# A transformer layer with sliding-window attention: scores in three PSUM banks, projections in two, the low part of the maximum on GpSimd, x loaded ahead of the weights

**Trace summary.** One profiled execution on the slowest core, in us unless ns is written; L12 is line 12 of the kernel. 1 busy time (PEld: TensorE's weight loads), 2 busy tenths in 40 slices (PEclk: granted clock), 3 DMA queues, 4 the chain that ended last, 5 costly groups with the idle time before them and its releaser, 6 DMA issues.

```text
span 1691.7 us, 29134 instructions; the slowest of 8 cores (1681.3 to 1691.7 us)
## 1 busy us (share of the span) xinstructions
PE 1618.7 (96%) x11257; PEld 745.4 (44%) x11460; DVE 984.4 (58%) x1593; ACT 712.9 (42%) x1005; POOL 334.0 (20%) x374
## 2 busy tenths in 40 slices
PE   5999989999999999989999999999999999999997
PEld 3444434444444444434444444444444444444443
DVE  3677868888898978886344435345244353443223
ACT  4555666767676666667322313213122131231111
POOL 2133434444444444445100000000000000000000
PEclk8999999999999999999999999999999999999999
DMA  9813463545545421455753523423435234332102
GB/s 220 135 44 67 78 120 76 101 108 101 114 88 107 82 52 63 138 150 188 237 137 112 124 80 108 125 75 113 112 98 126 75 125 100 100 104 71 51 12 76
DMA packets 131890, 177.20 MB, mean 105 GB/s; under 512 B 68912, under 2 KB 101808, under 8 KB 128944
## 3 DMA queue, kind: packets, MB, share of 16 engines
q1 hardware_dynamic: 126096, 135.48, 29.2%
q0 software_dynamic: 5664, 39.85, 11.7%
HBM read 132.31 MB, written 67.11 MB: 118 GB/s over the span
## 4 chain that ended last, share of the span: by engine, by line
PE 87%; DVE 6%; issue 3%; ACT 2%; DMA 1%; SPq 0%; DVEq 0%; ACTq 0%
PE ps L598 26%; PE ps L579 24%; PE ps L560 11%; PE ps L551 6%; PE ps L454 5%; PE ps L516 5%; PE ps L488 4%; PE ps L499 3%; DVE neg_sb L671 2%; PE ps L531 1%; DVE neg_sb L674 1%; DMA xe_sb<-x 1%; PE ps L477 1%; ACT pT_sb L788 1%; DMA cl_sb<-ctx 1%
## 5 line engine op out<-in xcount | busy, mean ns | idle before, releaser
L579 PE MATMUL ps<-x2T_sb,w_sb 128*128 128x512 bf16 x1912 | 421.0, 379 | 4.4 <-ACT hb_sb L826 2.3
L788 ACT ACTIVATE pT_sb<-ps 128x1024 bf16<-128x1024 f32 x320 | 327.4, 1023 | 179.7 <-PE ps L499 135.1
L867 POOL TENSOR_TENSOR pT_sb<-pT_sb,masks_sb 128x512 bf16<-128x512 bf16 (+1 forms) x320 | 307.8, 962 | 458.5 <-ACT pT_sb L788 458.4
L671 DVE TENSOR_REDUCE neg_sb<-ps 128x2 f32<-128x1024 f32 (+2 forms) x256 | 304.7, 1190 | 68.6 <-PE ps L454 68.2
L579 PEld LDWEIGHTS ps<-x2T_sb,w_sb 128*128 128x128 bf16 x1952 | 190.7, 98 | 233.4 <-ACT hb_sb L826 3.3
L598 PE MATMUL ps<-w2a_sb,hb_sb 128*128 128x512 bf16 x1006 | 225.3, 379 | 0.9
L725 DVE TENSOR_TENSOR f_sb<-ps,b_sb 128x1024 f32<-128x1024 f32 x32 | 39.2, 1225 | 299.5 <-PE ps L598 299.5
L598 PEld LDWEIGHTS ps<-w2a_sb,hb_sb 128*128 128x128 bf16 x1024 | 100.3, 98 | 120.8
L454 PE MATMUL ps<-kT_sb,qT_sb 64*128 64x128 bf16 (+3 forms) x1216 | 125.1, 280 | 18.5 <-DVE neg_sb L671 16.2
L560 PE MATMUL ps<-xnT_sb,wk_sb 128*128 128x512 bf16 (+1 forms) x518 | 131.7, 378 | 6.5 <-DVE xnT_sb L663 2.4
L551 PE MATMUL ps<-wv_sb,xnT_sb 128*128 128x512 bf16 x536 | 136.2, 380 | 0.4
(11 more groups left out here) (80 smaller groups left out, 1406.2 us busy)
## 6 DMA issues: line engine op xcount, KB each, us to landing
x_sb<-x SPq DMA_DIRECT2D x62, 512.0 KB, 4.5
ctx<-cx_sb SPq DMA_DIRECT2D x64, 256.0 KB, 2.8
cl_sb<-ctx SPq DMA_DIRECT2D x32, 512.0 KB, 4.2
x<-x_sb SPq DMA_DIRECT2D x32, 512.0 KB, 5.1
xo_sb<-x SPq DMA_DIRECT2D x32, 512.0 KB, 4.0
o<-f_sb SPq DMA_DIRECT2D x32, 512.0 KB, 2.9
w1b<-w POOLq DMA_DIRECT2D x8, 1024.0 KB, 9.5
w2b<-w POOLq DMA_DIRECT2D x8, 1024.0 KB, 9.0
```

The costliest lines, as they stand in the source:

```text
L579: mm = pe.matmul(ps_h[n % 4], w1[:, ci * 1024 + e8 * 128:ci * 1024 + e8 * 128 + 128], x2T[:, e8 * 512:e8 * 512 + 512], start=(e8 == 0), st ...
L671: v.reduce_max(nb[:, 2 * p:2 * p + 2], ps_S.rearrange("p (h k) -> p h k", h=2)[:, :, 0:n], axis=AX, negate=True)._wait_ge(s_S, pair_no(u, ...
L788: a.activation(pT[u % 2][:, 1024 * p:1024 * p + 1024], ps_T, ACT.Exp)._wait_ge(s_T, pair_no(u, p)).then_inc(s_ex, 1)
L867: g.tensor_tensor(part, part, mask, op=ALU.mult)._wait_ge(s_ex, pair_no(u, p)).then_inc(s_mk, 1)
```

**Starting point.**

- time, median of 3: 1694.51 us
- the profiled execution: 1693.29 us, span of its slowest core 1691.7 us
- spans of the 8 cores: 1681.3 to 1691.7 us
- busy: TensorE, VectorE, ScalarE, GpSimd: 1618.7, 984.4, 712.9, 334.0 us
- chain that ended last: TensorE 87%, VectorE 6%, issue 3%, ScalarE 2%, DMA 1%
- of it, maxima (lines 671 and 674): 2% and 1%

**Computes.**

```python
x = x + layernorm(attention(layernorm(x)))          # 4 x 8192 tokens, E = 1024
x = x + layernorm(ffn(layernorm(x)))
# attention: 16 heads of D = 64; q = (x @ Wq.T + bq) / sqrt(64), k = x @ Wk.T + bk, v = x @ Wv.T + bv
#   query i sees the keys |i - j| <= 256; softmax over them; out = probs @ v
# ffn: relu(x @ W1 + b1) @ W2 + b2, inner size 4096
```

**Patch.** The scores of each head go to one of three PSUM banks in turn; each head has its own maximum and its own semaphore count, and a head's scores wait for the maximum of three heads before. The projection ring has two banks instead of three. The low part of the maximum is computed on GpSimd. In the prelude the statistics of tiles are spread between the other work, all early x tiles are awaited before the second and third weight blocks are loaded, and x tiles 8 and 9 are loaded later.

```diff
 def prelude():
-    return (norm(0) + turned(0) + norm(1) + kq(0, 0) + kq(0, 1) + turned(1) + norm(2) +
-            kq(0, 2) + turned(2) + kq(1, 0) + kq(1, 1))
+    def stats(t):
+        return [("l0", t), ("l1", t)]
+
+    def apply(n):
+        t0, m = BATCHES[n]
+        return [("rs", n), ("nm", n)] + [(kind, t) for t in range(t0, t0 + m) for kind in ("ap", "tr")]
+
+    return (stats(2) + stats(3) + apply(0) + stats(4) + turned(0) + kq(0, 0) +
+            stats(5) + apply(1) + stats(6) + kq(0, 1) + turned(1) +
+            stats(7) + apply(2) + kq(0, 2) + turned(2) + kq(1, 0) + kq(1, 1))
...
-    ps_S = ps[:, 0:1024]
+    ps_S = [ps[:, at:at + 512] for at in (0, 512, 2560)]
...
-    ps_J = [ps[:, 2560 + 512 * i:3072 + 512 * i] for i in range(3)]
+    ps_J = [ps[:, 3072 + 512 * i:3584 + 512 * i] for i in range(2)]
...
-                        mm = pe.matmul(ps_S[:, 512 * hd + col:512 * hd + col + n],
+                        mm = pe.matmul(ps_S[m % 3][:, col:col + n],
...
-                        if first and pair_no(u, p) > 1:
-                            mm._wait_ge(s_mx, pair_no(u, p) - 1)
-                        first = False
-                mm.then_inc(s_S, 1)
+                        if i == 0 and m >= 3:
+                            mm._wait_ge(s_mx, m - 2)
+                        if i == len(work) - 1:
+                            mm.then_inc(s_S, 1)
...
-                    if e8 == 0 and n >= 3:
-                        mm._wait_ge(*emptied[user[n - 3]])
+                    if e8 == 0 and n >= 2:
+                        mm._wait_ge(*emptied[user[n - 2]])
...
+                for hd in range(2):
+                    m = 2 * pair_no(u, p) - 2 + hd
+                    if p < 4:
+                        n = 128 * (4 - first_key(g, p) + p)
+                        v.reduce_max(nb[:, 2 * p + hd:2 * p + hd + 1], ps_S[m % 3][:, 0:n],
+                                     axis=AX, negate=True)._wait_ge(s_S, m + 1).then_inc(s_mx, 1)
+                    else:
+                        v.reduce_max(nb[:, 8:16].rearrange("p (q h) -> p h q", h=2)[:, hd, :],
+                                     ps_S[m % 3].rearrange("p (q k) -> p q k", q=4),
+                                     axis=AX, negate=True)._wait_ge(s_S, m + 1).then_inc(s_mx, 1)
...
-                    v.scalar_tensor_tensor(view[:, :, :, 1], both, 1.0, view[:, :, :, 0], op0=ALU.mult,
-                                           op1=ALU.subtract)._wait_ge(s_mh, 2 * u + 1).then_inc(s_mh, 1)
...
         load_kq(0)
-        for i in range(2, 4):
-            g.wait_ge(s_x[i], 16)
+        for i in range(4):
+            g.wait_ge(s_xe[i], 16)
         load_kq(1)
         load_kq(2)
-        for i in range(4):
-            g.wait_ge(s_xe[i], 16)
...
+            if it[0] == "S" and it[2] == 4:
+                u = it[1]
+                both = neg[:, 24 * (u % 2) + 16:24 * (u % 2) + 24].rearrange("p (q h) -> p q h", h=2)
+                view = mh[u % 2][:].rearrange("p (q h c) -> p q h c", q=4, h=2)
+                g.tensor_tensor(view[:, :, :, 1], both, view[:, :, :, 0], op=ALU.subtract)._wait_ge(
+                    s_mh, 2 * u + 1).then_inc(s_mh, 1)
...
-        for t in range(4, 10):
+        for t in range(4, 8):
             load_x(t)
...
                 if t < 4:
                     sp.wait_ge(s_ap, t - 1)
+                    load_x(t + 6)
                     load_x(t + 8)
```

More of the change, by code:

```diff
@@ L78 @@
 BATCH_OF = {t: n for n, (t0, m) in enumerate(BATCHES) for t in range(t0, t0 + m)}
[L81 to L85, removed]
 def turned(n):
@@ L448, in tensor_program @@
                     work = [(4 * g + i, (128 * i, (4 * g + i + 4) % RING * 128, 128)) for i in range(4)]
-                first = True
-                for qt, (col, ks, n) in work:
+                for i, (qt, (col, ks, n)) in enumerate(work):
                     for hd in range(2):
+                        m = 2 * pair_no(u, p) - 2 + hd
                         rows = slice(64 * hd, 64 * hd + 64)
                         qs = (j * RING + qt % RING) * 128
-                        mm = pe.matmul(ps_S[:, 512 * hd + col:512 * hd + col + n],
+                        mm = pe.matmul(ps_S[m % 3][:, col:col + n],
                                        qT[rows, qs:qs + 128],
@@ L474, in tensor_program @@
                 n = use[it]
-                pe.wait_ge(*emptied[user[n - 3]])
+                pe.wait_ge(*emptied[user[n - 2]])
                 for i in range(4):
-                    mm = pe.matmul(ps_J[n % 3][:, 128 * i:128 * i + 128],
+                    mm = pe.matmul(ps_J[n % 2][:, 128 * i:128 * i + 128],
                                    mh[u % 2][:, 128 * i:128 * i + 128], ident[:], start=True, stop=True)
@@ L523, in tensor_program @@
                 n = use[name]
-                out = ps_J[n % 3]
+                out = ps_J[n % 2]
                 if name[0] == "h":
@@ L567, in tensor_program @@
         pe.wait_ge(s_ex, 5 * NU)
-        pe.wait_ge(s_mx, 5 * NU)
+        pe.wait_ge(s_mx, 10 * NU)
         for it in forder:
@@ L668, in vector_program @@
                 nb = neg[:, 24 * (u % 2):24 * (u % 2) + 24]
[L669 to L676, removed]
+                for hd in range(2):
+                    m = 2 * pair_no(u, p) - 2 + hd
+                    if p < 4:
[6 more added lines that the diff above has]
+                                     axis=AX, negate=True)._wait_ge(s_S, m + 1).then_inc(s_mx, 1)
+                if p == 4:
                     v.tensor_tensor(nb[:, 16:24], nb[:, 0:8], nb[:, 8:16], op=ALU.min)._wait_ge(
-                        s_mx, pair_no(u, p)).then_inc(s_neg, 1)
+                        s_mx, 2 * pair_no(u, p)).then_inc(s_neg, 1)
                     view = mh[u % 2][:].rearrange("p (q h c) -> p q h c", q=4, h=2)
@@ L703, in vector_program @@
                 v.tensor_tensor(slot[:, 520 * hv:520 * hv + 520].rearrange("p (h d) -> p h d", d=65)[:, :, 0:64],
-                                ps_J[use[name] % 3].rearrange("p (h d) -> p h d", d=64),
+                                ps_J[use[name] % 2].rearrange("p (h d) -> p h d", d=64),
                                 bv[:, 512 * hv:512 * hv + 512].rearrange("p (h d) -> p h d", d=64),
@@ L782, in scalar_program @@
                 u = it[1]
-                a.copy(mT[u % 2][:], ps_J[use[it] % 3])._wait_ge(s_pj, filled[it]).then_inc(s_ja, 1)
+                a.copy(mT[u % 2][:], ps_J[use[it] % 2])._wait_ge(s_pj, filled[it]).then_inc(s_ja, 1)
             elif kind == "T":
@@ L792, in scalar_program @@
                 g, c = name[1], name[2]
-                out = ps_J[use[name] % 3]
+                out = ps_J[use[name] % 2]
                 if name == ("k", 0, 0):
@@ L813, in scalar_program @@
                 ci = name[2]
-                a.activation(h_of(ci), ps_J[use[name] % 3], ACT.Relu, bias=b1[:, ci:ci + 1])._wait_ge(
+                a.activation(h_of(ci), ps_J[use[name] % 2], ACT.Relu, bias=b1[:, ci:ci + 1])._wait_ge(
                     s_pj, filled[name]).then_inc(s_ja, 1)
```

**Effect.** New time over old: 1.0047, so close to no change.

The changed kernel took 1700.45 us, the median of 5 runs, against 1693.64 us for the kernel before on the same chip: the ratio is 1.0047, with an interval of 1.0036 to 1.0058. It is slower by some 7 us, and 17 us less had been forecast.

A forecast was written before the change was run, and what follows sets the result against it. TensorE's matrix work was taken as the bound in mid-attention. Idle cuts of about 8, 5 and 4 us plus 4 at the start, less 4 for the ring, gave net 17 us: 1677 us, range 1660 to 1696.

The forecast's parts named there:

- the start: Prelude: loading x first ends the first tiles' normalization sooner, though weights land later; 4 us of the start go.
- the smaller ring: Projections: two banks in place of three give back about 4 us, waiting for evictions queued behind exponentials and maxima.
- the third score bank: Attention scores: three banks with a maximum a head should make the 60.3 us of weight-load waits nearly vanish.
- strongest way to the other side: Projections: each bank waits about 0.2 us for its eviction, 38 us over 64 units, giving about 1712 us.
- The scores' wait: Attention: 60.3 us of weight-load waits for the maximum, most hidden behind streaming matmuls, should nearly vanish.
- the shorter queue: VectorE: 68 us of low parts leave, 22 us of extra maxima come; its queue gets some 46 us shorter.
- The idle time that the sum drew on: TensorE from 100 to 300 us: of 11.96 us idle about 8 go.
- the middle and the end: Attention: about 4 us of TensorE's idle time go in the middle and about 5 at the end.

**Why the prediction was wrong.**

The prediction was 1677 us, 17 us faster, with a range of 1660 to 1696 us; the kernel takes 1700.45 us, above the range and on the other side. The main cause is that two parts of the change cost more than the rest gives. Two projection banks in place of three cost 11 us: put alone into the kernel before, they made it take 1702.26 us against 1691.05, ratio 1.0068. Weight blocks that wait for four x tiles cost 9 us: with that one wait put back into the changed kernel the ratio went from 1.0047 to 0.9995. Against them stands one large gain, the low part of the maximum on GpSimd: alone it made the kernel take 1684.28 us against 1692.21, ratio 0.9954. The steps that failed are thus the start, forecast to win 4 us, and the smaller ring, priced at 4 us. A third is the gain ascribed to the third score bank.

In the rows PE is a matmul of TensorE, PEld its weight load, DVE VectorE, ACT ScalarE and POOL GpSimd. A unit is 512 queries of two heads; there are 64, and the cast that makes the high part of a unit's maximum on VectorE marks where each begins.

**The start was to win 4 us and lost 8.** The step said that x first ends the normalization sooner and that its weights land later, and summed this as a gain without asking which of the two TensorE meets next. It meets the weights. In the kernel before, the second block of weights was issued at 8.03 us, and in the changed one at 21.15 us, behind the last of the four x tiles; both rows are of GpSimd, which issues them (start, duration, instruction, idle time before it):

```profile
8.03 0.53 POOL L838 DMA_DIRECT2D wk_sb<-wk  x1 [5.26 <-DMA x_sb<-x]
```

```profile
21.15 0.53 POOL L840 DMA_DIRECT2D wk_sb<-wk  x1 [18.38 <-DMA xe_sb<-x]
```

TensorE stood 6.76 us before the second k projection, and because its queue keeps its order, the turning of x tiles 4 and 5 stood behind it, and VectorE stood 9.69 us for that turning with the statistics of tile 7 behind it:

```profile
35.12 0.69 DVE L664 CAST xnT_sb<-ps 128x512 bf16<-128x512 f32 x1 [9.69 <-PE ps L469]
```

So the later tiles were normalized later, though their data had come. The first cast, which marks the first unit, moved from 57.3 to 65.2 us (mean of 8 cores); with the wait put back it came at 54.3.

**The ring was priced at 4 us and cost 11.** The step named the waits of projections for evictions, and gave as their reason that evictions queue behind exponentials and maxima; it had no row for their size. The runs show another reason. The cost sits in the first twelve units, where the projections of two groups of tokens are packed between the slots and TensorE comes round to a bank before it is empty. In the changed kernel one such place reads (start, duration, instruction, idle time before it):

```profile
183.70 0.39 PE L478 MATMUL ps<-ident_sb,mh_sb 128*128 128x128 bf16 x4
...
185.11 0.81 PE L561 MATMUL ps<-xnT_sb,wq_sb 128*128 128x512 bf16 x3
...
186.02 0.84 ACT L810 ACTIVATE qT_sb<-ps,bqs_sb 128x256 bf16<-128x256 f32 x2 [0.21 <-PE ps L561]
186.91 1.47 PE L552 MATMUL ps<-wv_sb,xnT_sb 128*128 128x512 bf16 x6 [0.99 <-ACT qT_sb L810]
```

The q projection ends at about 185.9 us and the turned maximum has used the other bank. So the v projection must take q's own bank, and stands for the whole eviction, 0.99 us. The eviction is not late: ScalarE had stood idle for 0.21 us and waited for the projection. So it is in six of the seven places with a matmul wait, where the evicting engine stood idle for 0.21 to 0.49 us just before; in the seventh ScalarE came straight from an exponential. It is the length of an eviction, not a queue before it, that TensorE pays. The Trainium skill, in Perfetto Trace Analysis under Optimizing Tensor Performance, asks that independent matmul groups rotate through different banks so that an eviction overlaps the next group's matmuls; this trace agrees, with 10.0 us of weight-load waits in eight places when the ring is cut to two. The prediction's strongest way to the other side was this ring, at 0.2 us for every projection and 1712 us in all. The few waits that there are, of 0.8 to 1.05 us each in the matmuls' rows, made the kernel before take 1702.26 us.

**The scores' wait was read as worth up to 17 us together with the shorter queue, and the third bank was worth at most about 2.** The step took 60.3 us of weight-load waits for the maximum as a wait "most of it hidden" that three banks would let go. The third bank did remove most of the matmuls' wait, but not the time. With low part and start as before, cutting the ring to two banks and adding the third score bank took that wait from 16.0 us to 3.8 (mean of 8 cores, 70 to 780 us; 2.5 in the changed kernel). Yet attention took 739.5 us instead of the 741.5 with the two-bank ring alone, and the kernel's ratio was 1.0070 against 1.0068. TensorE ran on to the next wait in its queue: the exponential (4.6 to 10.5 us) and VectorE's scaling (none to 3.9). Much of the weight loads' row had been no loss in the first place, as it counts the time a weight load stands behind streaming matmuls: from 60 to 720 us the kernel before has only this row of matmuls for the maximum (total, times, longest):

```profile
PE ps L454 <- DVE neg_sb L671: 8.8, 16, 1.4
```

In the timeline of the changed kernel a score's weight load shows 0.42 us put down to the maximum, while the matmuls before it run on until 403.95 us:

```profile
403.14 0.81 PE L561 MATMUL ps<-xnT_sb,wk_sb 128*128 128x512 bf16 x3
...
403.88 0.10 PEld L455 LDWEIGHTS ps<-kT_sb,qT_sb 64*128 64x128 bf16 x2 [0.42 <-DVE neg_sb L677]
```

The idle time that the sum drew on was read wrongly too. Of 11.96 us without a matmul from 100 to 300 us, 8 were to go. But 4.86 of them are one stop of TensorE on that core that no wait explains, and the matmuls' waits for the maximum come to 4.4 us there. These are all their waits for the maximum, and the stop (total, times, longest; 100 to 200 us, then 200 to 300 us):

```profile
PE ps L454 <- DVE neg_sb L671: 4.2, 5, 1.3
```

```profile
PE ps L488 <- issue: 4.9, 1, 4.9
...
PE ps L454 <- DVE neg_sb L671: 0.2, 1, 0.2
```

**The low part gave the gain that was forecast for the middle and the end.** The prediction had no term of its own for it: it counted 68 us off VectorE's queue, netted them with 22 us of extra maxima, and credited the banks and the shorter queue together. Alone, the move took attention from 731.9 to 722.7 us: 3.5 us from unit 12 to unit 52 and 5.3 in the last eleven, where 4 and 5 had been forecast for the middle and the end. In the kernel before VectorE was busy 52.23 of the 60 us from 700 to 760 us, within the last eleven units, and TensorE 50.32. In these units the matmuls' wait for the maximum fell from 10.7 to 5.4 us (mean of 8 cores), as much as the units became shorter. So the two sizes came out about right, and not by the third bank, which shows no gain there. VectorE's busy time fell by 33 us in the changed kernel, not by 46. Nor was the low part's price on VectorE its own work. Of 64 low parts 56 took about 1.06 us and 8 took 0.20 us. The timeline of the kernel before shows a long one beside a mask product on GpSimd (start, duration, instruction):

```profile
399.08 1.15 POOL L867 TENSOR_TENSOR pT_sb<-pT_sb,masks_sb 128x512 bf16<-128x512 bf16 x1 [1.93 <-ACT pT_sb L788]
399.23 1.05 DVE L682 SCALAR_TENSOR_TENSOR mh_sb<-neg_sb,mh_sb 128x8 bf16<-128x8 f32 x1
```

The mask product begins 0.15 us earlier and ends at 400.23; the low part ends at 400.28. So it is with all 56, which began 0.13 to 0.16 us after a mask product and ended 0.05 us after its end; none of the 8 short ones began more than 0.01 us after one, and four ran with no mask product near. The Trainium skill, in SBUF — State Buffer under Who interferes with whom, says that a VectorE instruction with two SBUF inputs contends with a GpSimd instruction that reads SBUF, that the port pair they share is an exclusive lock, and that the order of issue decides which of them blocks the other. This trace agrees for the order in which GpSimd comes first, with 1.06 us for 0.20 us of work. On GpSimd the low part stands in line with the masks and takes 0.23 us.

**The sum, as measured.** Held weights +10.9 us, the rest of the new start -4.9, the bank changes +1.9 in the start (the ring alone 1.4), the ring +9.5 in attention, the third score bank -2.0, the low part -8.6 (from 739.5 to 730.9 us). Together +6.8 us at the last cast, where the two profiles differ by 6.3; the medians of the times differ by 6.8. These are means of 8 cores of one profile each, so each term is good to a microsecond or so, and the third bank's 2 us, which the times do not show, may be nothing. By stretch, the changed kernel lost 7.9 us up to the first cast and 6.3 more up to unit 12, then won 3.6 up to unit 52 and 4.3 in the last eleven units. Not settled is which part of the new start gives 4.9 us back, the order of the statistics or the later loads of x tiles 8 and 9, and how the low part won its 3.5 us from unit 12 to unit 52, where the matmuls' wait for the maximum was small before.

**What to carry to other kernels.**

Before a bank is moved from one ring to another, find the densest stretch of the ring that gives it up and count there how many uses lie between a fill and its reuse; a mean over the kernel hides it. If the reuse follows at once, the length of one eviction is the price, even when the evicting engine is idle. A wait row of TensorE is worth what the end moves when only that wait is taken away: here a third score bank took 12 us of matmul waits away for at most 2 us of time, since the next wait in the queue took their place. Idle time of one core is not a wait until a row names what it waited for: 4.86 of 11.96 us were a stop that no wait explains. When loads are put in another order, ask which of them the first engine in line meets next, and what stands behind it in its queue.

**What the runs showed of the hardware.**

On VectorE an instruction of eight elements per partition with two inputs in SBUF took 1.06 us in the 56 of 64 cases in which a GpSimd instruction of about 1.15 us had begun 0.13 to 0.16 us before it, and 0.20 us otherwise. It shows as busy time of VectorE, so the busy share overstated what VectorE did by about 48 us (56 times 0.86).

In each profile some cores show one to three stops of TensorE in attention, of 1.0 to 5.2 us each, that no wait of the profile explains, and others none. Behind the two told of here the clock was lower. In the kernel before (start, duration, instruction, idle time before it):

```profile
238.01 0.61 PE L488 MATMUL ps<-mT_sb,ones_sb 64*128 64x512 bf16 x2 [4.86 <-issue]
```

The granted clock was 0.83 from 230 to 240 us and 0.82 from 240 to 250. The changed kernel has such a stop of 4.00 us that ends at 355.48 us on its slowest core, with a granted clock of 0.71 from 355 to 365 us. Its three cores without one ended first (1686.5 to 1692.2 us against 1694.0 to 1699.0). So single cores differ by more than the change moved the time; means over the cores were needed to see it. What causes the stop was not tried.
